# Low products two substeps behind the high ones through a whole four-layer graph network

## The diff under test

The high products of n are now followed by the low products of n-2 for every n above 4, to the end of the main loop, where two sets of low products are then left instead of one. The number of warming matmuls before the first product goes from 17 to 14. Eight tiles instead of six are converted in halves, with the products of each half waiting for that half alone. The tile that ScalarE's queue loads as its third is tile 3 instead of tile 4. One standard deviation moves behind tile 3, one behind tile 10, and one conversion of features behind tile 11.

```diff
-    TWO_BEHIND = (4, 20)
-    WARM = 17
-    HALVED = 6
+    TWO_BEHIND = 4
+    WARM = 14
+    HALVED = 8
...
-        FIRST_STD = {2: 1, 6: 2, 9: 3, 34: 4, 46: 5, 58: 6, 62: 7, 75: 8, 87: 9}
+        FIRST_STD = {3: 1, 6: 2, 10: 3, 34: 4, 46: 5, 58: 6, 62: 7, 75: 8, 87: 9}
...
-        FIRST_HI = {4: 1, 10: 2, 16: 3}
+        FIRST_HI = {4: 1, 11: 2, 16: 3}
...
-        BY_ACT = (0, 2, 4)
+        BY_ACT = (0, 2, 3)
...
-                if n == TWO_BEHIND[1]:
+                if n > TWO_BEHIND:
                     lo_products(n - 2)
-                if TWO_BEHIND[0] < n < TWO_BEHIND[1]:
-                    lo_products(n - 2)
-                elif n > 0 and n != TWO_BEHIND[0]:
+                elif 0 < n < TWO_BEHIND:
                     lo_products(n - 1)
...
+            lo_products(len(substeps) - TAIL - 2)
             lo_products(len(substeps) - TAIL - 1)
```

## The computation

```python
# x: 4096 x 128, adj: 4096 x 4096 (dense storage, float32)
h = relu(layernorm(x)); x = x + (adj / rowsum) @ h @ W_in + (adj.T / rowsum_of_T) @ h @ W_out
h = relu(layernorm(x)); x = x + swish(adj @ swish(adj @ h @ W + b) @ W + b)
h = relu(layernorm(x)); x = x + relu(norm(adj + I) @ h @ W + b)     # D^-1/2 (A + I) D^-1/2
h = relu(layernorm(x)); x = x + relu(norm(adj + I) @ (h @ W) + b)
return x
```

## Where the time went without the edit

| | |
|---|---|
| median of three runs | 1105.31 us |
| profiled execution | 1104.94 us, span 1103.1 us |
| TensorE matmul busy | 1098.1 us (100%), 5034 matmuls |
| VectorE busy | 1046.0 us (95%) |
| ScalarE busy | 916.5 us (83%) |
| DMA, mean over the span | 370 GB/s |
| granted TensorE clock | 1.00 in all stretches read before 1090 us |
| chain that ended last | PE 98%, issue 1% |
| of it by line | 62% line 852 (high products), 31% line 869 (low products), 4% line 899 (weight products) |

### One profiled run, no edit

How to read it: one execution, slowest core, us unless ns; L and a number is a source line. 1 busy time by engine, 2 the same in 40 slices (tenths; PEclk the granted TensorE clock), 3 DMA queues, 4 the chain that set the end, 5 groups by cost and what they waited for, 6 DMA issues and landing times.

```text
span 1103.1 us, 15560 instructions
## 1 busy us (share of the span) xinstructions
PE 1098.1 (100%) x5034; PEld 915.1 (83%) x5034; DVE 1046.0 (95%) x1433; ACT 916.5 (83%) x1326; POOL 35.6 (3%) x29
## 2 busy tenths in 40 slices
PE   9999999999999999999999999999999999999999
PEld 7888888888888888888888888888888888888887
DVE  7999999999999999989989899999989999999987
ACT  7999998899879588878787788888888988987774
POOL 3000000000000000000000012111100000000000
PEclk9999999999999999999999999999999999999999
DMA  9999999999998999999999999999999999999993
GB/s 349 408 410 406 404 409 391 348 397 409 346 366 333 329 409 409 409 407 378 353 357 406 383 325 370 371 371 351 364 400 352 363 371 349 374 380 409 374 342 131
DMA packets 113985, 408.41 MB, mean 370 GB/s; under 512 B 12656, under 2 KB 14192, under 8 KB 113904
## 3 DMA queue, kind: packets, MB, share of 16 engines
q1 hardware_dynamic: 113328, 405.72, 96.4%
q10 hardware_dynamic: 576, 1.70, 0.5%
HBM read 405.27 MB, written 2.10 MB: 369 GB/s over the span
## 4 chain that ended last, share of the span: by engine, by line
PE 98%; issue 1%; POOL 0%; DMA 0%; DVE 0%; ACT 0%; ACTq 0%; POOLq 0%
PE bank L852 62%; PE bank L869 31%; PE bank L899 4%; POOL act_raw L407 0%; DMA x_sb<-in_x_dram 0%; PE bank L889 0%; PE bank L891 0%; PE bank L935 0%; PE bank L930 0%; ACT a_hi L438 0%; DVE act_raw L617 0%; DVE zt L602 0%; ACT h_hi L464 0%; DVE h_lo L631 0%; DVE x_sb L831 0%
## 5 line engine op out<-in xcount | busy, mean ns | idle before, releaser
L596 DVE TENSOR_TENSOR a_lo<-raw,a_hi 128x1024 fp32r<-128x1024 f32 x560 | 657.5, 1217 | 28.9 <-ACT a_hi L436 15.8
L852 PE MATMUL bank<-a_hi,h_hi 128*128 128x512 f32 x1388 | 431.8, 392 | 0.1
L869 PE MATMUL bank<-a_lo,h_hi 128*128 128x512 f32 x1400 | 430.8, 389 | 0.0
L852 PE MATMUL bank<-a_hi,h_lo 128*128 128x512 f32 x1388 | 427.8, 389 | 0.0
L436 ACT ACTIVATE a_hi<-raw 128x1024 fp32r<-128x1024 f32 x368 | 373.3, 1054 | 54.6 <-PE bank L852 40.6
L869 PEld LDWEIGHTS bank<-a_lo,h_hi 128*128 128x128 f32 x1400 | 262.8, 188 | 54.8
L852 PEld LDWEIGHTS bank<-a_hi,h_lo 128*128 128x128 f32 x1388 | 260.6, 188 | 54.4
L852 PEld LDWEIGHTS bank<-a_hi,h_hi 128*128 128x128 f32 x1388 | 257.2, 188 | 51.1 <-ACT a_hi L438 0.5
L438 ACT ACTIVATE a_hi<-raw 128x1024 fp32r<-128x1024 f32 x186 | 196.0, 1056 | 20.7 <-DMA raw<-in_adj_dram 5.9
L596 DVE TENSOR_TENSOR a_lo<-acc,a_hi 128x1024 fp32r<-128x1024 f32 x144 | 170.5, 1215 | 3.2 <-ACT a_hi L436 0.9
L436 ACT ACTIVATE a_hi<-acc 128x1024 fp32r<-128x1024 f32 x144 | 145.7, 1055 | 15.0 <-PE bank L852 13.8
(11 more groups left out here) (93 smaller groups left out, 457.6 us busy)
## 6 DMA issues: line engine op xcount, KB each, us to landing
raw<-in_adj_t_dram SPq DMA_DIRECT2D x493, 512.0 KB, 6.9
acc<-in_adj_t_dram SPq DMA_DIRECT2D x144, 512.0 KB, 6.3
raw<-in_adj_dram SPq DMA_DIRECT2D x128, 512.0 KB, 9.1
out_dram<-x_sb SPq DMA_DIRECT2D x7, 256.0 KB, 6.3
raw<-in_adj_t_dram ACTq DMA_DIRECT2D x3, 512.0 KB, 8.0
x_sb<-in_x_dram SPq DMA_DIRECT2D x3, 512.0 KB, 9.7
x_sb<-in_x_dram SPq DMA_DIRECT2D x2, 128.0 KB, 6.5
x_sb<-in_x_dram SPq DMA_DIRECT2D x1, 256.0 KB, 9.7
```

Of the source, the lines that this page charges most:

```text
L596: dve.tensor_tensor(sub_lo_of(n), sub_raw(n), sub_hi_of(n).bitcast(F32), ALU.subtract).then_inc(sub_lo, 1)
L852: last = pe.matmul(bank[half][:, :], weights, sub_hi_of(n)[:, half * GW:(half + 1) * GW], start=start and weights is hi_w, stop=False)
L869: last = pe.matmul(bank[half][:, :], hi_w, sub_lo_of(n)[:, half * GW:(half + 1) * GW], start=False, stop=stop)
```

## A guess before measuring

The matrix engine was taken to set the time, its stream without a hole from about 25 us. The sum was 1105.3 + 6.0 (six copy waits) - 1.3 (start) = 1110.0 us, 8 in 10 between 1108.0 and 1111.4.

## On the chip

The kernel now needs 0.57% more time.

The changed kernel takes 1111.20 us, the median of six runs (1111.03 to 1111.45), against 1105.07 us for the kernel before in the same rounds: 6.1 us more, a ratio of 1.0057 with a 95% interval of 1.0046 to 1.0067. The forecast was 1110.0 us, between 1108.0 and 1111.4.

What follows compares the result with a forecast made beforehand.

Steps and rivals of the forecast that it cites:

- The size of a wait: Bank copy before the weight product, six places: 0.20 us to start, 0.60 copying, 0.2 to first matmul; 1.0 each, +6.0.
- The term for the start: Kernel start: earlier first product, moved standard deviation and conversion, less about 0.4 us per extra halved tile; -1.3 us in all.
- moving low products elsewhere in a full stream removes nothing: Matrix engine's stream from about 25 us: no hole, 1.36 us per substep, so moving low products there gains nothing.
- strongest other way: Full stream: hidden short low-part waits removed, equalling six stalls, start gaining 1.5 us: 1103.8 us; faster by over 0.2%: 0.05.

## Afterwards

### Why the prediction held, and where its sum was off

**The main cause of the measured 6.1 us is six waits of TensorE for a bank copy.** At six places the product with the weights stands right behind the high and low products of the second substep after a run's end (a run is the 32 tiles that one pair of banks adds up). ScalarE must copy the finished bank first, and may do so only after the run's last low products. With low products one substep behind, one high and one low set (1.36 us) lay between those and the weight product. With two substeps, nothing lies between. With that order made at the six places alone in the old kernel, it took 1110.87 us against 1104.83; with those places alone put back in the new one, 1105.82 against 1104.89 for the old. The Trainium skill ("TensorE: Matmul & The Clock Gate", "Step-by-step: what each phase is for") states that the "MATMULs themselves stay in program order"; the trace agrees: at 483.84 us the last low pair starts, and the high products of the next tile, whose conversion had ended at 478.4, do not pass the weight product that waits until 485.14.

**The size of a wait was right, but for its last part.** Forecast was 1.0 us each (0.20 until the copy starts, 0.60 for it, 0.2 to the first matmul), 6.0 in all. Measured were 0.95 each, 5.7 in all, by the start times of the weight products, which both kernels run in the same order: 0.85 of standing (0.20, 0.60 and only 0.05 to the first matmul) and about 0.1 of slower matmuls behind the gap, which the forecast did not have. The copy of 512 columns took 0.60 us. The Trainium skill ("ScalarE: Activation LUTs", "What ACT_TABLE_LOAD costs") has a formula for an operation with immediate scale and bias, 186 ns and 0.833 ns for each column; an estimate from it for 512 columns is 0.61 us, and the trace agrees.

**The term for the start failed.** The prediction took 1.3 us off for fewer warming matmuls and the moved standard deviation and conversion. Its own parts do not add up to that: 0.4, 0.74 and 0.3 gained, less 0.4 for each of two more halved tiles, make 0.6. And all of it was to reach the end. Really the high products of tile 20 were 0.73 us early (36.55 against 37.28 us), and by the first weight product at 165 us nothing was left of it: the distance there was -0.42 us, but the changed kernel then owes a low set of 0.45. The step that failed is that a gain at the start is taken off the total whole, because the stream behind it has no hole. The stream was full, but close behind its supply: from 57 to 120 us ScalarE and VectorE, 97% and more of the time busy, convert at the same moments in both kernels. The same tile's conversion starts at 112.05 and 112.09 us; TensorE took it at 113.89 before and at 113.37 after, 0.24 us behind the conversion's end and with a hole ahead of it. The distance of two brings each high product forward by one low set and uses up part of the same slack. With the start alone the kernel took 1104.67 us against 1104.83, a difference that can't be told from none, and its trace went from 0.88 us ahead at tile 20 to 0.26 at the first weight product; with the distance alone it took 1111.57, against 1111.20 with both.

**One wait was not foreseen.** The prediction said that moving low products elsewhere in a full stream removes nothing, and it counted nothing as added outside the six places either. But high products then want everything they read 0.45 us earlier. In sweep 4 the low features were just in time (ready at 943.49 us, used at 943.55, 0.06 late); after the change TensorE stood 0.49 us for them. The weight products behind it are 0.42 us later for it.

So the sum was 6.0 - 1.3 = +4.7, and the start times read 5.7 + 0.4 + 0.0 = +6.2 for a measured 6.1. The range held since the two missed terms, 1.3 and 0.4 us, were small beside the one that counted, but narrowly: both missed on the same side, and 1111.20 us lies 0.2 below its upper end of 1111.4. A stall sized 0.3 us too high in all, and a kernel before that took 1105.07 us and not 1105.3, together took some 0.5 us off the error.

**The forecast's strongest other way did not happen.** It was that short waits for low parts, hidden by modelled matmul ends, are won back by the second substep of distance. With only the six places put back, so that nearly the whole body ran at the distance of two, the kernel took 1105.82 us, not less than 1104.89.

What stays open: the 0.9 us by which that last kernel stood above the old one can hardly be told from none (ratio 1.0006, 0.9997 to 1.0016). Of it, 0.5 is the wait for low features in its trace. The trace is of its slowest execution (of 1105.20 to 1106.57 us) and has another 1.2 us lost before 120 us, where ScalarE once waited 1.65 us for the transfer of a tile; how much of the median's remaining 0.4 has this cause is not shown. With the weight products moved by a substep instead, the kernel took 1107.03 us: the six waits of TensorE vanished, but ScalarE still stood 28.5 us at the six copies, a new wait cost 0.55 us early in sweep 4, and the one for the low features grew from 0.42 to 0.68. Lost lead of the conversions fits this: just ahead of the new wait a tile was converted 0.51 us before its use, against 1.90 in the old kernel, and with the six places put back it was 1.39 and that wait was gone. No run tested the lead by itself.

### What to carry to other kernels

When work is moved later in an in-order stream, look for what reads its result: the slack is the work that stands between the producer's last instruction and the consumer, and it must cover the hand-over (here 0.20 us to start, 0.60 for the copy, 0.05 back, and some 0.1 for slower matmuls behind the hole). Six places of 768 substeps made 5.7 of 6.1 us here, and putting these alone back kept the rest of the order at little cost. A gain at the start of a full stream reached the end here only as far as the engines that feed it had slack (0.88 us at tile 20, 0.23 at the tail, with the start changed alone); compare the times of the feeding engines in the trace, not only the holes of the engine that bounds.

### What was not expected of the hardware

- A hole in TensorE's stream cost more than the hole. Behind the six holes the group of weight products took 0.92 instead of 0.81 us, and behind the hole at 113 us a high pair took 0.54 instead of 0.45. A high pair behind a group of weight products took 0.54 in both kernels, with a hole or without.
- The view of waits understates holes of TensorE: 0.69 us each for the six where the starts of its matmuls show 0.85, and 4.1 us in all for a loss of 5.7.
- A wait of ScalarE that costs nothing can cost lead. It stood 3.4 us at each of the six copies before and 4.7 us after. Where TensorE stood for 0.95 us too, the conversions lost 0.4 us of their lead behind the copy (3.65 to 3.25 us); with the weight products moved, where TensorE did not stand, they lost 1.35 (to 2.30).
